# Attention block with a Strassen-like MLP: hidden rows turned one step earlier, weights split by wider operations, first inputs split while constants load

**Profile.** The page is one execution under the profiler, slowest core; times in us unless marked ns, Lnnn a source line. Parts: engine busy times, 40 slices in busy tenths (PEclk is TensorE's granted clock), DMA queues, the critical chain, the costliest instruction groups (busy, mean ns, idle before and its releaser), DMA issues. The chain is left out here.

```text
span 2131.4 us, 52654 instructions
## 1 busy us (share of the span) xinstructions
PE 1805.8 (85%) x20879; PEld 1657.4 (78%) x20879; DVE 1429.1 (67%) x2072; ACT 1194.9 (56%) x1910; POOL 1113.0 (52%) x836
## 2 busy tenths in 40 slices
PE   3889998989989989989989986324999999999998
PEld 2778888878878878878878886323998898898987
DVE  3477777777778777777777776445666566666655
ACT  3456666666666656656666665444444444444443
POOL 1366556656655665665665655445444443444443
PEclk8999999999999999999999997656999999999999
DMA  3367776676676666667666668511122312322230
GB/s 113 80 129 146 153 147 140 148 158 140 145 158 143 142 150 143 145 143 148 148 148 137 148 137 161 158 71 28 48 58 65 71 48 60 79 54 49 68 66 31
DMA packets 637388, 240.00 MB, mean 113 GB/s; under 512 B 595088, under 2 KB 595536, under 8 KB 637264
## 3 DMA queue, kind: packets, MB, share of 16 engines
q1 hardware_dynamic: 637264, 238.16, 50.3%
HBM read 64.05 MB, written 25.17 MB: 42 GB/s over the span
## 5 line engine op out<-in xcount | busy, mean ns | idle before, releaser
L388 POOL TENSOR_TENSOR prob_s<-prob,prob_s 128x1024 f16<-128x1024 f32 x192 | 433.2, 2268 | 225.1 <-ACT prob_s L382 220.2
L1174 PE MATMUL up_ps<-hTc,w_c 128*128 128x128 f16 x5376 | 343.8, 230 | 132.1 <-DVE u L1393 66.5
L777 ACT ACTIVATE prob<-bank_s,nmax 128x512 f32<-128x512 f32 x512 | 320.4, 687 | 228.8 <-DVE nmax L899 228.8
L1174 PEld LDWEIGHTS up_ps<-hTc,w_c 128*128 128x128 f16 x5376 | 335.8, 104 | 141.4 <-issue 106.3
L899 DVE TENSOR_REDUCE nmax<-bank_s 128x2 f32<-128x1024 f32 x256 | 307.6, 1218 | 89.2 <-PE bank_s L656 86.4
L1190 PE MATMUL down_ps<-w_c,g 128*128 128x256 f16 x2688 | 303.9, 273 | 2.6 <-DVE g L1408 2.5
L1190 PEld LDWEIGHTS down_ps<-w_c,g 128*128 128x128 f16 x2688 | 260.2, 98 | 32.1 <-DVE g L1408 3.2
L1506 POOL TENSOR_TENSOR g_sum<-g 128x256 f32<-128x256 f32 x64 | 52.5, 821 | 386.9 <-DVE g L1408 316.0
L1249 ACT ACTIVATE g<-u,b1c,up_inv 128x256 f32<-128x256 f32 x256 | 132.9, 590 | 199.8 <-DVE u L1393 199.8
L382 ACT ACTIVATE prob_s<-prob 128x1024 f16<-128x1024 f32 x192 | 202.8, 1058 | 1.6
L1388 DVE TENSOR_TENSOR u<-first_up,up_ps 128x512 f32<-128x512 f32 x64 | 44.0, 688 | 221.2 <-PE up_ps L1174 135.1
(11 more groups left out here) (215 smaller groups left out, 4445.6 us busy)
## 6 DMA issues: line engine op xcount, KB each, us to landing
ctx_raw<-in_ctx_in SPq DMA_DIRECT2D x16, 512.0 KB, 4.3
x_raw<-in_x SPq DMA_DIRECT2D x16, 512.0 KB, 4.7
lat_scratch<-lat SPq DMA_DIRECT2D x16, 512.0 KB, 2.8
w_part<-in_w SPq DMA_DIRECT2D x16, 512.0 KB, 4.4
lat_b<-lat_scratch SPq DMA_DIRECT2D x16, 512.0 KB, 4.1
mid_scratch<-lat_b SPq DMA_DIRECT2D x16, 512.0 KB, 3.6
mid<-mid_scratch SPq DMA_DIRECT2D x16, 512.0 KB, 4.4
res<-lat_scratch SPq DMA_DIRECT2D x16, 512.0 KB, 3.6
```

The source lines that it names most:

```text
L388: engine.tensor_tensor(prob_s[:, p % SLOTS, :, 1, :], prob[:, p % SLOTS], prob_s[:, p % SLOTS, :, 0, :], ALU.subtract).then_inc(low_at(b, ...
L777: act.activation(prob[:, p % SLOTS, i, :], bank_s[:, u % G, :], ACT.Exp, bias=nmax[:, u:u + 1]).then_inc(s_exp, 1)
L1174: mm = pe.matmul(up_ps[:, pos, i * P:(i + 1) * P], w1_c[:, j, wp, wo, m:m + P], hT[:, a, hp, 2 * ho + c, :], start=(n == 0 and c == 0), st ...
```

**Starting point.**

| what | us |
|---|---|
| median of 3 runs (lowest, highest) | 2131.42 (2125.21, 2134.38) |
| profiled execution, its span | 2133.21, 2131.4 |
| TensorE matmul busy | 1805.8 (85%) |
| VectorE, ScalarE, GpSimd busy | 1429.1, 1194.9, 1113.0 |
| waits of up products for VectorE's gather (L1393) | 66.5 in 5 waits, longest 32.0 |
| waits of up products for hTc from the transposing DMA | 47.7 in 15 waits, longest 12.3 |
| granted TensorE clock, 1573 to 1575 us, share of full speed | 0.57 |
| granted TensorE clock, 1577 to 1581 us | 1.00 |

**Reference program.**

```python
def reference(x, ctx, mask, ...):
    x = L0_xattn(x, ctx, ...)            # cross attention over channels, 16 x 256 x 512, + x
    return L1_xattn(ctx, x, mask, ...)

def L1_xattn(x, latents, mask, ...):     # 16 heads of 32
    residual = latents
    ...                                  # q, k, v, scores, softmax, weighted values
    attn_out = attn_out @ out_w + out_b + residual
    out = rmsnorm(attn_out, postnorm_w)  # x * rsqrt(mean(x^2) + eps) * w
    out = gelu(out @ mlp_w1 + mlp_b1) @ mlp_w2 + mlp_b2   # 512 -> 2048 -> 512
    return out + residual
```

**Change tried.** Start: the three small weights are loaded ahead of the first inputs; the large weights and most constants are issued after the first block has ended, which now waits for none of them. The low part of the first x is made by VectorE in place of GpSimd.

Between the stages: the scales of the MLP are worked out in stage A's last iteration, and the first block of w1 is loaded there, into the buffer of the inputs. The postnorm weight goes to the hidden rows in place of the rows of w1, so each weight needs only one scale. Blocks lie in the order of the split, which then takes one wide operation with its scale for three blocks, in place of four or one for scaling and two for the rounding. In tile 0, w2's split of step j moves from the step before to step j.

Every tile: the rounding of the next tile's rows moves from ScalarE's step 1 to step 0, the low part from VectorE's step 2 to step 1; loading, norm and sums move to the tile before, in step 3.

```diff
@@ load_small
-                early(sp, 0)
                 for st, (hi, lo, src), s in zip(stages, wts, raw_loaded):
                     sp.dma_start(st[:], src).then_inc(s, 16)
-                early(sp, 1)
-                for dst, src in consts:
-                    sp.dma_start(dst, src).then_inc(consts_loaded, 16)
+                early(sp)
...
-                rest(dve, consts_loaded, 16 * len(consts))
                 dve.wait_ge(lo_ready, len(wts))
@@ stage_a
+            def early(sp):
+                load(sp, 0)
+                for dst, src in ((bq[:], bq3), (bk[:], bk3), (idn[:], ident)):
+                    sp.dma_start(dst, src).then_inc(first_consts, 16)
...
+            for (raw, parts, src, scale), s in zip(big, w_loaded):
+                sp.dma_start(raw, chunks(src)).then_inc(s, 16)
...
+                        load_blocks(sp, inputs[:, :], weight_blocks(w1, 0, True), w1_first)
...
+                if isinstance(b, int) and b == B and s == 4:
+                    peaks()
+                if isinstance(b, int) and b == B and s == 7:
+                    levels()
@@ new helper
+def load_blocks(sp, raw, halves, loaded):
+    r = raw.rearrange("p (b c m) -> p b c m", b=4, c=2)
+    sp.dma_start(r[:, 1:3].rearrange("p b c m -> p (b c) m"), halves[0]).then_inc(loaded, 16)
+    for b, part in ((0, halves[1][:, 0:2]), (3, halves[1][:, 2:4])):
+        sp.dma_start(r[:, b], part).then_inc(loaded, 16)
@@ stage_b, sync
             for t in range(TILES):
-                if t + 1 < TILES:
-                    load_mid(t + 1)
                 if t:
                     store(t - 1)
                 load_res(t)
                 if t + 1 < TILES:
                     transposes(t + 1)
+                if t + 2 < TILES:
+                    load_mid(t + 2)
@@ stage_b, scalar
-            def scale1(s):
...
-                for c in range(HC):
-                    part = r[:, c * HALF:(c + 1) * HALF]
-                    ins = act.activation(part, part, ACT.Identity, scale=pws[:, c:c + 1])
...
+                act.activation(w_c[:, s, 0, 0:3].rearrange("p o n -> p (o n)"), raw[s][:, HALF:4 * HALF], ACT.Identity,
+                               scale=scale[:, 0:1]).then_inc(hi, 1)
...
             def tile(t, first=False, more=True):
                 for j in range(STEPS):
                     if first and j + 1 < STEPS:
...
+                        weights1(j + 1)
                     first_of_up(t, j)
+                    if first:
+                        weights2(j)
                     gelu(t, j)
                     if j == 1 and not first:
                         first_of_down(t - 1)
                     gelu_round(t, j)
...
-                    if j == 1 and more:
+                    if j == 0 and more:
                         hidden_round(t + 1)
@@ stage_b, vector
+                for j, part in enumerate((mid[:, 1:3], mid[:, 0:4:3])):
+                    dve.scalar_tensor_tensor(out=part, in0=part, scalar=rms[:, bass.ds(t * QB + j, 1)], in1=pw_two,
+                                             op0=ALU.mult, op1=ALU.mult).then_inc(normed, 1)
...
                     if j == 1 and not first:
                         results(t - 1, t * STEPS + 2)
-                    if j == 2 and more:
+                    if j == 1 and more:
                         hidden_rest(t + 1)
+                    if j == STEPS - 1 and more2:
+                        norm(t + 2)
@@ stage_b, gpsimd
             def tile(...):
                 for j in range(STEPS):
                     if first and j + 1 < STEPS:
                         weight_sums1(j + 1)
+                    if first:
+                        weight_sums2(j)
                     gelu_sums(t, j)
-                    if first and j + 1 < STEPS:
-                        weight_sums2(j + 1)
-                    if j == 0 and more:
+                    if j == 0 and first:
                         hidden_sums(t + 1)
                     if j == STEPS - 1:
                         residual(t)
+                        if more2:
+                            hidden_sums(t + 2)
```

More of the change, by code:

```diff
@@ L200, in build, with weight_blocks @@
         wmax = both.enter_context(nc.sbuf_tensor("wmax", [P, B], F32))
-        stage_a(nc, x, ctx_in, mask, wq3, bq3, wk3, bk3, wvT, bv, q_w, q_b, kv_w, kv_b, out_w, out_b,
-                ident, lat_dram, mid_dram, ssq, idn, w1, w2, wmax)
-        stage_b(nc, post_w, w1, b1, w2, b2, lat_dram, mid_dram, ssq, wmax, idn, out)
+        inputs = both.enter_context(nc.sbuf_tensor("inputs", [P, 4 * HALF], F32))
+        pw_row = both.enter_context(nc.sbuf_tensor("pw_row", [P, N], F32))
+        b1c = both.enter_context(nc.sbuf_tensor("b1c", [P, FB], F32))
+        scales = [both.enter_context(nc.sbuf_tensor(n, [P, 1], F32))
+                  for n in ("w1_scale", "w2_scale", "up_inv", "g_scale", "out_inv")]
+        w1_first = both.enter_context(nc.semaphore("w1_first"))
+        stage_a(nc, x, ctx_in, mask, wq3, bq3, wk3, bk3, wvT, bv, q_w, q_b, kv_w, kv_b, out_w, out_b,
+                ident, lat_dram, mid_dram, ssq, idn, w1, w2, post_w, b1, wmax, inputs, pw_row, b1c, scales, w1_first)
+        stage_b(nc, w1, w2, b2, lat_dram, mid_dram, ssq, inputs, pw_row, b1c, scales, w1_first, out)
+def weight_blocks(w, s, m_axis):
+    rows = w.rearrange("(c p) m -> p c m", p=P)
+    if m_axis:
+        return [rows[:, :, s * HALF + i * C:s * HALF + (i + 1) * C] for i in range(2)]
+    return [rows[:, 4 * s:4 * s + 4, i * C:(i + 1) * C] for i in range(2)]
+def load_blocks(sp, raw, halves, loaded):
[3 more added lines that the diff above has]
+        sp.dma_start(r[:, b], part).then_inc(loaded, 16)
 def stage_a(nc, x, ctx_in, mask, wq3, bq3, wk3, bk3, wvT, bv, q_w, q_b, kv_w, kv_b, out_w, out_b,
-            ident, lat_dram, mid_dram, ssq, idn, w1, w2, wmax):
+            ident, lat_dram, mid_dram, ssq, idn, w1, w2, post_w, b1, wmax, inputs, pw_row, b1c, scales, w1_first):
     with ExitStack() as ctx:
@@ L230, in chunks @@
             return w.rearrange("(c p) m -> p c m", p=P)
[L232 to L242, removed]
+        bias_scaled, first_consts, consts_loaded = sem("bias_scaled"), sem("first_consts"), sem("consts_loaded_a")
+        x_raw, ctx_raw = (inputs[:, i * QB * N:(i + 1) * QB * N].rearrange("p (t n) -> p t n", t=QB) for i in range(2))
         mask_raw = sb("mask_raw", [SW, C], I32)
@@ L265, in stage_a @@
                    (w_raw[:, :, 3 * N:4 * N], ow, out_w, 1.0)]
[L267 to L276, removed]
+            def early(sp):
+                load(sp, 0)
+                for dst, src in ((bq[:], bq3), (bk[:], bk3), (idn[:], ident)):
+                    sp.dma_start(dst, src).then_inc(first_consts, 16)
+            load_small(nc, [(*wq_t, chunks(wq3)), (*wk_t, chunks(wk3)), (*wv_t, chunks(wvT))], early)
         hT = pair("hT", [P, HC, TB * P])
@@ L475, in fill @@
                 elif name == "wL":
+                    if b == 0:
+                        sp.dma_start(pw_row[:], post_w.partition_broadcast(P)).then_inc(mlp_consts, 16)
+                        sp.dma_start(b1c[:], b1).then_inc(mlp_consts, 16)
                     after(sp, part_read, b)
@@ L490, in fill @@
                         load_mask(sp, b + 1)
+            for (raw, parts, src, scale), s in zip(big, w_loaded):
+                sp.dma_start(raw, chunks(src)).then_inc(s, 16)
+            for dst, src in ((qbc[:], q_b), (kbc[:], kv_b[0]), (vbc[:], kv_b[1]), (bvc[:], bv),
+                             (ob_row[:], out_b.partition_broadcast(P))):
+                sp.dma_start(dst, src).then_inc(consts_loaded, 16)
             sp.wait_ge(mask_cleared, 1)
@@ L554, in l0 @@
                 if kind == "q":
-                    pe.wait_ge(split_lo, n * 2 + 1)
+                    pe.wait_ge(split_lo, 2 if isinstance(n, int) and n == 0 else n * 2 + 1)
                     mm = l0_project(bank, wq_t, x_s)
@@ L566, in l0 @@
                 elif kind == "T":
+                    if isinstance(n, int) and n == 0:
+                        pe.wait_ge(first_consts, 48)
                     pe.wait_ge(l0_norm, n * HC + j + 1)
@@ L676, in weigh, with peaks @@
                 mm.then_inc(av_filled, 1)
+            def peaks():
+                pe.wait_ge(level_step, 2)
+                pe.wait_ge(s_exp, B * UNITS)
+                for i in range(3):
+                    mm = pe.transpose(bank_s[:, 0, i * P:(i + 1) * P], wide[:, i, :], idn[:])
+                mm.then_inc(peaks_turned, 1)
             def step(b, s, prev, cur, more):
+                if isinstance(b, int) and b == B and s == 5:
+                    peaks()
                 if s % G == 0 and cur:
@@ L722, in l0 @@
                     if kind == "q":
+                        if isinstance(n, int) and n == 0:
+                            act.wait_ge(first_consts, 48)
                         ins = act.activation(q0_stack[:, :], bank[0:3 * D, :], ACT.Identity, bias=bq[:, 0:1])
@@ L935, in fill @@
```

(101 more changed lines are left out.)

158 lines of the change are left out of this document (76 added, 82 removed).

**Estimate beforehand.** Three places were taken to bound the time: the start, tile 0 up to tile 1, and each later tile. Gains of 9 + 58 + 35 = 102 us from 2131 gave 2029, predicted as 2030 us, range 1992 to 2072.

**Effect.** Change in run time: -2.4%.

The changed kernel takes 2081.66 us (median of 4 runs, 2078.98 to 2082.49) where the kernel before takes 2132.9 (4 runs of its own): ratio 0.9759, 95% interval 0.9725 to 0.9793. It is 51 us faster, half of the 102 us of the forecast, and outside the range of 1992 to 2072.

What follows compares the result with a forecast made beforehand.

Steps and rivals of the forecast that it cites:

- the later tiles: Tiles after tile 1: turning rows earlier removes hTc's wait, up to 3.9 us a tile; 2.3 kept over 15 tiles, 35 us.
- tile 0: MLP's first tile: scales and first w1 block leave TensorE's path, GpSimd sets the step; tile 1 begins about 58 us earlier.
- an earlier split of the first inputs: Kernel start: the first block ends near 10 to 11 us, so the split begins about 10 us earlier; 9 counted.
- The first product of tile 0: up(0, 0), after stage A: scales and first w1 block leave its path, so it comes about 9 us earlier.
- the 17 to 19: Tile 0 step in us: eight weight sums of 1.22, four gelu sums near 0.7, two ScalarE operations near 2 together.
- both operations that come ahead of a gather: Later tiles: VectorE's low part before step 2's gather, ScalarE's rounding before step 1's copy; 1 to 2 us new waiting.
- The rival that I priced at 2155 us: Later tiles: TensorE waits over 6 us a tile for gathers, costing 90 us; transition saves only 40. Slower: 0.02.
- My own theory: Later tiles, from the experiments: the loop gather, gelu, GpSimd sums, rounding, copy sets tile distance; hTc's wait lay nearly beside it.

**Why the prediction was wrong.**

The direction was right and the size was double the measured one: 102 us forecast, 51 measured (2132.9 to 2081.7 us, ratio 0.976). Two terms of the sum failed: the later tiles, with 35 us, gave nothing, and tile 0, with 58 us, gave 37 to 43. Faster it is, above all, because tile 0 of the MLP got 37 us shorter, and the largest single cause, 25 us of those, is that ScalarE no longer passes over each weight block to scale it before GpSimd may sum it: with such a pass put back into the changed kernel, the stretch from stage A's end to tile 1's first gather grew from 115.6 to 140.6 us, and the kernel took 2104.0 us.

**The start: right.** I had 9 us for an earlier split of the first inputs. It is 11.7: the first matmul comes at 12.65 us, not 24.46, and the same instruction late in stage A is still 11.7 us earlier.

**The end of stage A: not in the sum.** Another 5.0 us between the last batch's latents and TensorE's last work. TensorE waits there 8.4 us for turned probabilities, 10.7 before, and its granted clock is 0.89, 0.83 before. No run took this apart; it stays open why.

**Tile 0: the right causes, over-sized.** I had 58 us from the scales worked out earlier, the first weight block loaded early and the scaling gone. Counted to tile 1's first up product it is 42.9 us, to its first gather 36.9. The first product of tile 0, for which I had 9 us, comes 6.0 earlier relative to stage A. Each of the two steps with eight weight sums takes 24.8 us and not the 17 to 19 I had added up from GpSimd's operations taken alone. Beside VectorE a weight sum of 1.26 us takes 2.66 to 3.32 us, and GpSimd sits idle up to 6.69 us a step until gelu and its low part are through ScalarE and VectorE, as two rows of its timeline after the change show:

```profile
1385.81 3.32 POOL L1516 TENSOR_TENSOR w_sum<-w_odd,w_sum 128x512 f32<-128x512 f32 x1
...
1397.16 2.45 POOL L1526 TENSOR_TENSOR g_sum<-g 128x256 f32<-128x256 f32 x1 [6.69 <-DVE g L1429]
```

Of the 36.9 us, the scaling pass is 25.0. Another 7.1 is the load of tile 1's rows, which before stood on the DMA queue behind a wait for the second split of w2: moved ahead of it in the kernel before, that alone shortened the same stretch from 152.5 to 145.4 us. The few us left (36.9 - 25.0 - 7.1 = 4.8, if the parts add up) were not tested: the scales worked out earlier and the order of w2's split.

**The later tiles: the step that failed.** I took TensorE's wait for the turned rows (2.1 us a tile) and the slow product behind it (1.8 us, at a granted clock near 0.57) as time on the path, 3.9 us a tile, and kept 2.3 of it, 35 us. The tiles moved no closer at all: 41.78 us apart before, 41.74 after. A wait at the head of a product shows only that hTc (the next tile's turned rows) came last there. How much later it came than the next thing was not in that row. Beside it ran a loop through three engines: VectorE gathers a product, ScalarE does gelu, GpSimd sums, ScalarE rounds, ScalarE copies the next first product, VectorE gathers. It takes 9.16 us a step bare, about as much as TensorE needs for its two products (9.28), and most steps hold more than that: from gather to gather the four steps of a tile took 9.47, 11.11, 10.66 and 10.54 us before. When the kernel before had no turning DMA to wait for at all (later tiles using tile 0's rows again), tiles still stood 40.44 us apart, and the kernel took 2118.7 us: the wait and the clock behind it were worth 1.3 us a tile, a third of what I took. Those 1.3 us came with the slow product, not with the wait alone. In the kernel before, the last of the four steps took 9.17 us in the two tiles whose first product, after waits of 2.06 us, ran in 4.86 us, and 9.9 to 12.3 us in the twelve where it ran in 6.3 to 7.7. With the old turn of the rows put back into the changed kernel, waits of up to 3.2 us stood ahead of products of 4.86 us, and the step took 9.16 to 9.35 us.

**What the new order cost.** I had named both operations that come ahead of a gather, and given them 1 to 2 us as a new wait of TensorE. They lie in the loop nearly in full. Before, ScalarE's rounding of the next rows (some 1.7 us) shared its step with VectorE's results, so the two ran side by side and cost the loop once; after the change the rounding has step 0 to itself, and results and low part follow each other in step 1. The steps became 11.65, 10.91, 9.16 and 10.03 us. Beyond four bare steps that is 5.1 us a tile: 1.7 the rounding in step 0, 1.75 the low part in step 1, and 0.8 and 0.9 in steps 0 and 3, where the trace shows the next rows' sums on GpSimd beside VectorE's part of gelu, and the norm on VectorE beside GpSimd's sums. No run took those two apart. They are why the step into the next tile kept 10.0 us although the wait for hTc was gone and its first product ran at full clock in 13 of 14 tiles. Putting the rounding behind ScalarE's copy of the next first product, with nothing else moved, gave back 1.6 us a tile, and the kernel took 2056.3 us. Putting the old turn of the rows back into the changed kernel gave 2070.3 us: the new turn by itself makes this kernel 11 us slower, and the measured gain is all from the start, the end of stage A and tile 0. The rival that I priced at 2155 us was added up wrongly as well: its own terms, 2131 + 90 - 40, give 2181.

**My own theory missed once as well.** With the rounding moved so, moving VectorE's low part behind the gather too should have given some 20 us more and gave nothing (2056.8 us): the low part then ran beside GpSimd's sums, two of which grew from 0.73 to 1.31 and 1.71 us. The next gather came later by what the last had gained (9.17 to 10.74 us, after 10.91 to 9.43). The wait for the turned rows returned as well, 25.3 us in all, and cost at most 0.1 us a tile (10.06 to 10.15 us in the step where it lies).

**What to carry to other kernels.**

A wait on the busiest engine is worth only what it exceeds the next constraint by. Where engines pass work round in a loop, add up the loop from one visit to the next (here 9.16 us, against 9.28 us of matmuls) before a wait is booked as gain, and look at which releaser ends the idle time of the loop's other engines. Then place side work, which needs no new slot but must go somewhere, in the gap where its engine waits for the loop (behind the copy and ahead of gelu, here), never between the arrival of a result and the operation that passes it on. A pass that only prepares data for another engine can cost its full time there, even on an engine that is half idle: the scaling pass did, 25 us over tile 0.

**What the runs showed of the hardware.**

VectorE and GpSimd slow one another, enough to take back all that a move gives: a 128x256 sum of GpSimd takes 0.73 us alone and 1.71 beside a VectorE subtraction with two inputs in SBUF, which itself takes 1.75 us in place of 1.21. In tile 0, weight sums of 1.26 us took up to 3.32.

A lower granted clock cost time only where the gather waited for the product. In the changed kernel a first product of 6.49 us (4.86 at full clock) made the step around it 11.26 us long, where the like step of its neighbours has 10.00; third products of 6.41 to 6.49 us in four other tiles left the step around them at 10.9, as in every tile, since VectorE's low part of the next rows ended later than they did. So the clock's rise over the later tiles, 0.98 in place of 0.95 and 8.5 us less of TensorE's busy time, could not bring the tiles closer by itself. And the clock did not fall after each wait. Two rows of TensorE's timeline after the change, with nearly equal waits ahead, ran at different speed:

```profile
1539.58 6.46 PE L1245 MATMUL up_ps<-hTc,w_c 128*128 128x128 f16 x84 [2.26 <-DVE u L1414]
...
1623.14 4.86 PE L1245 MATMUL up_ps<-hTc,w_c 128*128 128x128 f16 x84 [2.28 <-DVE u L1414]
```

What told the two apart no run here shows.
